# Two output channels in one pointwise product, parted by rounding

## The diff under test

A pointwise product now makes two output channels at once: the weights of the second are scaled by 1/1024 and added to those of the first, in float16. VectorE rounds the PSUM sum to the first channel's whole number (the rounding constant is chosen by parity), TensorE subtracts that number from PSUM, and VectorE adds the first from the rounded copy and the second from what is left, scaled by 1024. The float32 sum of squares is multiplied with a column of ones instead of being transposed and reduced. ScalarE copies the high half of the normalised chunk from `g_ring` instead of forming it again from `X`, and does so later in the step. Small setup tensors move into a part of `sq_sum`.

```diff
+PACK = 1024.0
...
 def product_step(q, u, m):
 
     if q < NI - 2 or (q < NI - 1 and u < NU - 1):
-        return STEPS * (q + 1) + 9 + 2 * KC * (u + 1) + m // 2 * 2
+        return STEPS * (q + 1) + 9 + 2 * KC * (u + 1) + 2 * m
     if q < NI - 1:
-        return STEPS * NI + 8 + m // 4
-    return STEPS * NI + 9 + KC * (u + 1) + m // 2
+        return STEPS * NI + 8 + m
+    return STEPS * NI + 9 + KC * (u + 1) + m
+
+
+def first_add_step(q, u, m):
+
+    step = product_step(q, u, m)
+    return step + (3 if step < STEPS * NI + 8 and m % 2 == 0 else 1)
...
+PAIRS = [(q, u, m) for q in range(NI) for u in range(NU) for m in range(KC)]
+PRODUCTS = by_step((product_step(*pair), pair) for pair in PAIRS)
+SPLITS = by_step((product_step(*pair) + 1, pair) for pair in PAIRS)
+FIRST_ADDS = by_step((first_add_step(*pair), pair) for pair in PAIRS)
+SECOND_ADDS = by_step((product_step(*pair) + 2, pair) for pair in PAIRS)
...
-        lower = sb("lower", [P, 2, BP], BF16)
+        lower = sb("lower", [P, 2, BP], FP16)
+        whole = sb("whole", [P, BP], FP16)
...
-        pw = sb("pw", [P, KC, C], FP8)
+        pw = sb("pw", [P, KC, 2, P], FP16)
...
-        minus16 = sb("minus16", [P, P], BF16)
+        minus16 = sb("minus16", [P, P], FP16)
+        ones16 = sb("ones16", [P, 1], FP16)
+        ones = sb("ones", [P, 1], FP32)
...
+        def scratch(at, *shape):
+
+            n = shape[0] * (shape[1] if len(shape) > 1 else 1)
+            flat = sq_sum[:, 1, at:at + n]
+            return flat.rearrange("p (a b) -> p a b", b=shape[1]) if len(shape) > 1 else flat
+
+        wd, wds = scratch(0, KC, 9), scratch(64, KC, 9)
+        bnv = scratch(128, 8, KC)
+        bn_a, bn_r, bn_q = scratch(192, 2, KC), scratch(200, 2, KC), scratch(208, 2, KC)
+        bn_s, bn_m = scratch(216, 2, KC), scratch(224, 2, KC)
+        d_n2, d_r, d_q, d_s = scratch(256, KC), scratch(264, KC), scratch(272, KC), scratch(280, KC)
+        overlap, nearest, odd_half = scratch(320, 2), scratch(328, 2), scratch(336, 2)
+        odd = scratch(344, 2)
+        pw_signs = mid[:, 0, 0:2].rearrange("p a h (b n) -> p (a h b) n", n=C)
+        sign_pairs = pw_signs.rearrange("p k (j r c) -> p (k j) r c", j=2, r=2)
+        sign_products = lower[:].rearrange("p a (b c) -> p (a b) c", c=P)
...
-                sp.wait_ge(out_ok, 2 + q * (2 * CS) + (2 * KC * (b % NU) + KC * (b // NU) + (i + 1) * n))
+                done = q * CS + KC * (b % NU) + 2 * (b // NU) + (i + 1) * n // 2
+                sp.wait_ge(first_ok, done)
+                sp.wait_ge(second_ok, done)
...
+            pool.wait_ge(weights_ok, 1)
+            pool.wait_ge(diag_ok, KC * 9)
...
             def high(g, k):
 
                 at_least(act, sim_ok, NT * (g - 1))
-                a.activation(g_hi[:, g % 2, k], X[:, slot(g), k, block_px(g)], ACT.Identity,
-                             bias=aff_g[:, slot(g), 1, k:k + 1],
-                             scale=aff_g[:, slot(g), 0, k:k + 1]).then_inc(hi_ok, 1)
+                act.wait_ge(g_ok, KC * g + k + 1)
+                a.activation(g_hi[:, g % 2, k], g_ring[:, k % 2], ACT.Copy).then_inc(hi_ok, 1)
...
-                at_least(act, pw_ok, 2 * KC * (q * NU + u - 1))
+                at_least(act, pw_ok, KC * (q * NU + u - 1))
...
                     norm_chunk(g + 1, t)
-                    high(g + 1, t)
                 for q, i in UNITS.get(step - 2, []):
                     mids(q, i, 1)
                     mids(q, i, 0)
                 if returned(step + 1):
                     g_again(*returned(step + 1))
                 if g + 1 < BLOCKS:
+                    high(g + 1, t)
                     square(g + 1, t)
...
+            v.tensor_scalar(bn_packed[:], bn_i[:, 1, :], PACK, None, ALU.mult)
+            v.scalar_tensor_tensor(pw[:].rearrange("p k j c -> p (k j) c"), sign_pairs[:, :, 1], 1.0 / PACK,
+                                   sign_pairs[:, :, 0], ALU.mult, ALU.add)
+            v.tensor_tensor(sign_products, sign_pairs[:, :, 1], sign_pairs[:, :, 0],
+                            ALU.mult).then_inc(overlap_in, 1)
+
+            def rounding_points():
+
+                dve.wait_ge(overlap_mm, 1)
+                then(v.tensor_scalar(overlap, pwp[0][:, 0:2], 0.5, None, ALU.mult))
+                then(v.tensor_scalar(nearest, overlap, ROUND, ROUND, ALU.add, ALU.subtract))
+                then(v.tensor_tensor(odd_half, overlap, nearest, ALU.subtract))
+                then(v.scalar_tensor_tensor(odd, odd_half, 4.0, odd_half, ALU.mult, ALU.mult))
+                v.tensor_scalar(round_at[:], odd, ROUND, None, ALU.add).then_inc(weights_ok, 1)
...
-                v.reduce_sum(n2[:, g % 2], misc[:].rearrange("p (t c) -> p t c", t=NT), AX.X).then_inc(norm_used, 1)
+                v.tensor_copy(n2[:, g % 2], misc[:, 0:NT]).then_inc(norm_used, 1)
...
-            def finish(q, u, m):
-
-                n = m % KC
-                dve.wait_ge(pw_ok, 2 * CS * q + 2 * KC * u + m + 1)
-                dve.wait_ge(bias_ok, q * CS + KC * u + n + 1)
-                xv = X[:, q % 2, n, px(u + m // KC * NU)]
-                v.scalar_tensor_tensor(xv, pwp[m % 2][:], bn_i[:, 1, n:n + 1], xv, ALU.mult,
-                                       ALU.add).then_inc(out_ok, 1)
+            def split_pair(q, u, m):
+
+                n, j = q * CS + KC * u + m, m % 2
+                dve.wait_ge(pw_ok, n + 1)
+                at_least(dve, first_ok, n)
+                at_least(dve, rest_ok, n)
+                v.tensor_scalar(whole[:], pwp[j][:], round_at[:, j:j + 1], round_at[:, j:j + 1], ALU.add,
+                                ALU.subtract).then_inc(whole_ok, 1)
+
+            def add_first(q, u, m):
+
+                n, k = q * CS + KC * u + m, 2 * (m % 2)
+                dve.wait_ge(whole_ok, n + 1)
+                dve.wait_ge(bias_ok, q * CS + KC * u + k + 1)
+                xv = X[:, q % 2, k, px(u + m // 2 * NU)]
+                v.scalar_tensor_tensor(xv, whole[:], bn_i[:, 1, k:k + 1], xv, ALU.mult,
+                                       ALU.add).then_inc(first_ok, 1)
+
+            def add_second(q, u, m):
+
+                n, k = q * CS + KC * u + m, 2 * (m % 2) + 1
+                dve.wait_ge(rest_ok, n + 1)
+                dve.wait_ge(bias_ok, q * CS + KC * u + k + 1)
+                xv = X[:, q % 2, k, px(u + m // 2 * NU)]
+                v.scalar_tensor_tensor(xv, pwp[m % 2][:], bn_packed[:, k:k + 1], xv, ALU.mult,
+                                       ALU.add).then_inc(second_ok, 1)
...
+            rounding_points()
...
-                for q, u, m in PRODUCTS.get(step - 1, []):
-                    finish(q, u, m)
+                for q, u, m in FIRST_ADDS.get(step, []):
+                    if (q, u, m) not in SPLITS.get(step, []):
+                        add_first(q, u, m)
+                for q, u, m in SPLITS.get(step, []):
+                    split_pair(q, u, m)
+                for q, u, m in FIRST_ADDS.get(step, []):
+                    if (q, u, m) in SPLITS.get(step, []):
+                        add_first(q, u, m)
+                for q, u, m in SECOND_ADDS.get(step, []):
+                    add_second(q, u, m)
...
-                    last = t_.transpose(misc[:, t * P:(t + 1) * P], sq_sum[:, g % 2, t * P:(t + 1) * P],
-                                        ident[:])
+                    last = t_.matmul(misc[:, t:t + 1], sq_sum[:, g % 2, t * P:(t + 1) * P], ones[:],
+                                     start=True, stop=True)
...
             def pointwise(q, u, m):
 
-                n = m % KC
+                n, j = q * CS + KC * u + m, m % 2
                 if m == 0:
                     pe.wait_ge(mid_ok, 2 * (q * CS + KC * (u + 1)))
-                pe.wait_ge(out_ok, 2 * CS * q + 2 * KC * u + m + 1)
+                at_least(pe, second_ok, n - 1)
                 for k in range(KC):
-                    last = t_.matmul(pwp[m % 2][:], pw[:, k, n * P:(n + 1) * P],
-                                     mid[:, u % 2, k, m // KC], start=(k == 0), stop=(k == KC - 1))
+                    last = t_.matmul(pwp[j][:], pw[:, k, j], mid[:, u % 2, k, m // 2], start=(k == 0),
+                                     stop=(k == KC - 1))
                 last.then_inc(pw_ok, 1)
 
+            def take_whole_off(q, u, m):
+                pe.wait_ge(whole_ok, q * CS + KC * u + m + 1)
+                t_.matmul(pwp[m % 2][:], minus16[:], whole[:], start=False, stop=True,
+                          skip_group_check=True).then_inc(rest_ok, 1)
+
+            pe.wait_ge(overlap_in, 1)
+            for j in range(2):
+                for k in range(KC):
+                    last = t_.matmul(pwp[0][:, j:j + 1], sign_products[:, 2 * k + j], ones16[:], start=(k == 0),
+                                     stop=(k == KC - 1))
+            last.then_inc(overlap_mm, 1)
...
+                for q, u, m in SPLITS.get(step, []):
+                    take_whole_off(q, u, m)
```

(55 more changed lines are left out.)

## The computation

```python
# layer 0: x + dictionary layer of the group-normalised x
f_norm = x / norm(x, axis=1);  d_norm = dict / norm(dict, axis=1)
sim = einsum('bchw,nc->bnhw', f_norm, d_norm)
apm, index = min and argmin of (1 - sim) * 0.5 over the 512 rows
out = where(apm < 0.625, dict[index], x)

# layer 1: x + binary convolution of the group-normalised x
out = conv3x3_depthwise(sign(x), sign(w_dw))
out = batchnorm(out, g1, b1, m1, v1)
out = conv1x1(sign(out), sign(w_pw))       # 512 x 512, sums of +1 and -1
out = batchnorm(out, g2, b2, m2, v2)
```

## The kernel as it stood

| | before |
|---|---|
| median of 3 runs | 2746.49 us (2745.39 to 2747.34) |
| profiled execution, and its span | 2746.04 us, 2744.2 us |
| PE (TensorE matmul) busy | 2662.0 us, 97% |
| DVE busy | 2357.2 us, 86% |
| ACT busy | 2192.9 us, 80% |
| POOL busy | 2189.1 us, 80% |
| TensorE clock granted | 0.999 of full speed |
| chain that ended last: PE, DVE | 85%, 7% |

### One profiled run, no edit

The page is one execution under the profiler, slowest core; times in us unless marked ns, Lnnn a source line. Parts: engine busy times, 40 slices in busy tenths (PEclk is TensorE's granted clock), DMA queues, the critical chain, the costliest instruction groups (busy, mean ns, idle before and its releaser), DMA issues.

```text
span 2744.2 us, 44488 instructions
## 1 busy us (share of the span) xinstructions
PE 2662.0 (97%) x13936; PEld 1383.1 (50%) x13936; DVE 2357.2 (86%) x5319; ACT 2192.9 (80%) x3270; POOL 2189.1 (80%) x2189
## 2 busy tenths in 40 slices
PE   3989999999999999999999999999999999999998
PEld 1444555555555555555555555555555555555543
DVE  6998888888888888889888888888888888877775
ACT  5788887887888888887888888788788788888865
POOL 2888878888888888878888888887888888888864
PEclk9999999999999999999999999999999999999999
DMA  8344565656656556655655655565665665644433
GB/s 299 97 134 136 196 205 201 209 183 223 206 188 224 200 188 215 211 196 198 208 201 201 225 189 202 202 211 187 219 213 180 213 214 188 217 152 146 139 115 139
DMA packets 244668, 526.21 MB, mean 192 GB/s; under 512 B 22209, under 2 KB 22209, under 8 KB 244418
## 3 DMA queue, kind: packets, MB, share of 16 engines
q1 hardware_dynamic: 201792, 389.07, 39.6%
q0 software_dynamic: 40960, 134.25, 16.2%
q10 hardware_dynamic: 1682, 0.04, 0.0%
HBM read 389.06 MB, written 135.27 MB: 191 GB/s over the span
## 4 chain that ended last, share of the span: by engine, by line
PE 85%; DVE 7%; DMA 2%; issue 2%; POOL 2%; ACT 2%; SPq 0%; ACTq 0%; DVEq 0%; POOLq 0%
PE dwp L938 17%; PE pwp L955 15%; PE sim L894 14%; PE sim L896 14%; PE sim L895 14%; PE back L918 7%; DMA x_next<-in_x 2%; PE dwp L945 2%; PE misc L880 2%; DVE bn L649 2%; PE misc L907 1%; DVE back L744 1%; DVE X L752 1%; POOL rows L427 1%; DVE X L768 1%
## 5 line engine op out<-in xcount | busy, mean ns | idle before, releaser
L894 PE MATMUL sim<-dT_hi,g_hi 128*128 128x512 f16 x2048 | 777.1, 379 | 13.8 <-POOL g_lo L394 8.6
L896 PE MATMUL sim<-dT_hi,g_lo 128*128 128x512 f16 x2048 | 777.3, 380 | 0.0
L895 PE MATMUL sim<-dT_lo,g_hi 128*128 128x512 f16 x2048 | 777.2, 380 | 0.0
L517 ACT ACTIVATE sq_ring<-X,aff_q 128x512 f32<-128x512 f32 x512 | 412.1, 805 | 448.8 <-POOL sq_sum L387 448.8
L427 POOL DMA_INDIRECT rows<-table,row_at x512 | 493.1, 963 | 286.8 <-DVE row_at L736 160.0
L394 POOL TENSOR_TENSOR g_lo<-g_ring,g_hi 128x512 f16<-128x512 f32 x512 | 594.2, 1161 | 152.3 <-ACT g_hi L510 148.8
L938 PE MATMUL dwp<-plane,diag 128*128 128x512 bf16 x2304 | 545.7, 381 | 5.8 <-POOL plane L417 5.6
L717 DVE MAX8 tops<-sim 128x8 f32<-128x512 f32 x512 | 356.2, 696 | 218.7 <-PE sim L896 217.5
L955 PE MATMUL pwp<-mid,pw 128*128 128x512 fp8e4 x2048 | 483.7, 379 | 0.1
L524 ACT ACTIVATE g_sel<-X,aff 128x512 f32<-128x512 f32 x512 | 411.2, 803 | 6.5 <-DVE back L744 6.5
L503 ACT ACTIVATE g_ring<-X,aff_g 128x512 f32<-128x512 f32 x512 | 411.7, 804 | 2.9 <-DVE aff_q L708 1.6
(11 more groups left out here) (93 smaller groups left out, 3104.3 us busy)
## 6 DMA issues: line engine op xcount, KB each, us to landing
x_next<-in_x SPq DMA_DIRECT2D x448, 256.0 KB, 5.7
X<-in_x SPq DMA_DIRECT2D x96, 1024.0 KB, 6.7
out<-X SPq DMA_DIRECT2D x96, 1024.0 KB, 6.0
X<-in_x SPq DMA_DIRECT2D x64, 512.0 KB, 5.7
out<-X SPq DMA_DIRECT2D x64, 512.0 KB, 3.6
rows<-table,row_at POOLq DMA_INDIRECT x512, 5.7
rows<-in_L_conv_negative_dict SPq DMA_DIRECT2D x1, 1024.0 KB, 6.1
X<-in_L_conv_w_pw SPq DMA_DIRECT2D x1, 1024.0 KB, 8.6
```

The costliest lines, as they stand in the source:

```text
L517: a.activation(sq_ring[:, k % 2], X[:, slot(g), k, block_px(g)], ACT.Square, bias=aff_q[:, slot(g), 1, k:k + 1], scale=aff_q[:, slot(g), 0 ...
L894: t_.matmul(sim[t % 2][:], g_h, dT_hi[:, k], start=(k == 0), stop=False)
L895: t_.matmul(sim[t % 2][:], g_h, dT_lo[:, k], start=False, stop=False)
L896: last = t_.matmul(sim[t % 2][:], g_l, dT_hi[:, k], start=False, stop=(k == KC - 1))
```

## Timing with the edit

Slower: a run takes 1.6% more time than it did.

The kernel after takes 2788.82 us (2786.74 to 2792.01), the kernel before on the same chip 2746.69 us: ratio 1.0156, 95% interval 1.0143 to 1.0169. The change made the kernel slower by 42 us, where 2672 us were forecast.

What follows compares the result with a forecast made beforehand. TensorE was taken to bound the kernel: 2746 - 166 us of matmuls + 56 us of norms = 2636 us; with a third of VectorE's added 110 us given back, 2672 us, range 2610 to 2740.

Steps and rivals of the forecast that it cites:

- TensorE bounds the kernel before: Steady stretch: TensorE is busy 997.86 of 1000 us at full clock, VectorE 883, so the number of TensorE passes counts.
- 768 matmuls fewer, 56 us more for the norms, so about 110 us off TensorE: TensorE: 768 fewer matmuls at 0.216 us, -166 us; norms +0.44 us in 128 blocks, +56 us; alone it ends near 2636 us.
- VectorE fills up, to 923 us where TensorE needs 960: VectorE: 256 more passes at 0.70 us, +180 us, less about 70 of norm reduction: +110 us, 40 in each 1000.
- A third of the 110 us is given back: Step-by-step handover of sim buffers, uneven new operations and later high halves return a third of VectorE's 110 us: about 2672 us.
- The high halves come later: ScalarE's order: the later high halves are one reason for giving back a third of 110 us, with no size of their own.
- The strongest way to the other side: Weight loads don't overlap, VectorE stalls TensorE 0.5 us in 512 steps: 2890 us at worst, about 2794 tempered; slower 0.18.
- the dear norms: Norm passes on TensorE at 1.6 us a block, +94 us, joined to a quarter of the stall for about 2794 us.

## Afterwards

### Why the prediction was wrong

The main cause: the change takes work from TensorE and gives VectorE more, and TensorE, which works through its list in a fixed order, now waits for VectorE's results: 43.1 of every 1000 us in the steady stretch, against 2.0 before. With one of VectorE's three operations on a pair cut to a single column, the kernel took 2710.2 us instead of 2788.8, and the waits fell to 20.3 us; with all three operations kept, but the first add always next to its rounding, it took 2745.4 us, and the waits fell to 25.3 us.

- *TensorE bounds the kernel before.* Right. With only the new norms and the copied high halves, which add 0.37 us of TensorE's time in each of 128 blocks (47 us), the kernel took 37 us more, although VectorE had less to do.
- *768 matmuls fewer, 56 us more for the norms, so about 110 us off TensorE.* Right in size: 768 matmuls of 0.216 us went, and the eight one-column passes hold the queue for 0.80 us, where 0.87 was estimated (without a row for it: the pair of passes that it read, 0.14 us, would make 0.56). TensorE's work in a block fell from 20.6 to 19.67 us, and with the pairs' adds spread evenly blocks of 19.6 to 19.7 us were measured.
- *VectorE fills up, to 923 us where TensorE needs 960.* Nearly right: 919 and 957 of 1000 us were measured. The estimate of 0.70 us a pass was a little low, as the rounding takes 0.80 us: 136 us of busy time came, 110 were forecast.
- *A third of the 110 us is given back.* This is the step that failed: 37 us were allowed for waits between the engines, and that size was a guess. An image takes 166.0 us where TensorE's own work is 157.4 (8 x 19.67), so 8.6 us an image, 129 us in fifteen, went to waits: all of the gain and 24 us more. VectorE was busy for 153 us of an image (0.919 x 166), so at TensorE's own pace it had 4 us to spare. The forecast saw the uneven step, in which three of the pairs' operations meet, but charged it as a small friction. With the choice of the rows in front of it, that step makes VectorE late; TensorE waits 0.34 us at the next rounding, and some steps on VectorE waits for TensorE. A second effect of the late first add wasn't seen: stores wait for it in the queue that also loads the next image, and VectorE waited 34.8 us in the run for chunks that came late. With the first add next to its rounding that wait was gone, TensorE's wait for the depthwise rounding fell from 24.3 to 6.5 us in 1000, that for the pairs' rounding from 10.6 to 0.9, and the kernel took 43 us less. How much of it each of the two is worth stays open.
- *The high halves come later.* Seen, but given no price. In the trace GpSimd's low half and its packing come later with them, and VectorE's choice of the rows, four columns wide, doesn't end before the packing ends. With the old norms, and with VectorE's statistics shortened by 137 us, the regular block kept its 20.1 to 20.2 us, so the amount of work on either engine doesn't set it. With the copy back in its place the kernel took 2772.0 us, and that block 19.87. So the place of the copy cost 17 us; that it acts in a loop through ScalarE, GpSimd and VectorE is read from the traces, and no run changed the packing alone.
- *The tail* (what follows the last image's sum) wasn't looked at. It lost 14 us against before instead of gaining. There a pair passes through TensorE, the rounding, two adds and back before the next pair's matmuls may start, 4.75 us a pair. With the second add moved ahead of the next rounding it took 2.17 us, and the kernel 2769.4 us.
- *The strongest way to the other side,* VectorE stalling TensorE in each of 512 steps, is what happened, at 0.22 us a step (43.1 us in the 193 steps of 1000 us) and without the dear norms that the forecast put beside it. That its 2794 us lie near the measured time is therefore in part luck: it had half of the stall and 94 us of norms that didn't come.

What stays open: the longer blocks. Eight regular ones would make 161.2 us, and an image takes 166.0. In one of the others VectorE waited 3.71 us for a streamed chunk of the next image, and TensorE 2.00 us for the rounding behind it; before, VectorE waited 25.7 us in all for such chunks and TensorE hardly waited for VectorE. With the first add next to its rounding the waits for chunks were gone, but an image still took 163.3 us, with blocks of up to 22 us. The single gains also aren't to be added: the early copy was worth 17 us alone and 15 us with the shorter statistics, and no other two were tried together.

### What to carry to other kernels

When work moves from the engine that bounds a kernel to one that is 88% busy, compare the two for each step of the schedule and not only for the whole: here the same work, moved by two steps, was worth 43 us. Look also for what waits for an operation that is put off, down to the queue of the stores and the loads behind them, and for whom the receiver shares something with; here a four-column operation was tied to GpSimd's timing. And price the drain by itself: a round trip between two engines that is hidden in the steady stretch is bare at the end.

### What the runs showed of the hardware

Two of VectorE's operations with two inputs in SBUF stood still while GpSimd's arithmetic ran: one on four columns took 1.03 us instead of 0.16 and ended with GpSimd's, and an add that took 0.75 us alone took 2.92 us, across two operations of GpSimd's. The adds that read one input from PSUM kept 742 ns. The Trainium skill, on the page "SBUF — State Buffer" (Who interferes with whom), says that a VectorE instruction with two SBUF inputs contends with a GpSimd instruction that reads SBUF, and that the order of issue decides who blocks. The traces agree for the four columns, where GpSimd's operation began first, and show more for the add: it lost its place a second time, to a GpSimd operation that began 1.12 us after it. Beside GpSimd's gather the same add was not held up (after, 0.73 us at 1642.62):

```profile
1642.37 1.00 POOL L457 DMA_INDIRECT rows<-table,row_at  x1 [0.76 <-DVE row_at L780]
```

The rounding with two constants read per partition took 804 ns, and the same operation from PSUM to float16 with immediate constants 674 ns.

The last 25 us of the change, busy time by engine and the granted clock:

```profile
2760.00:2785.00 25.00, 9.85 (x21) 2.46 (x21) 10.66 (x15) 0.00 (x0) 0.00 (x0) 0.50 0.38 142
```

TensorE was busy for 9.85 us and its granted clock was 0.50, which is 1.2 of 2.4 GHz; from the last depthwise matmul on it had waited more than 2 us for VectorE in front of each pair. The four matmuls of a pair took 1.66 us there (2761.25 to 2762.91), and 0.86 us in the steady stretch. With the shorter chain, where it waited 0.6 to 1.0 us a pair, they still took 0.87 us 11 us before the end (2761.10 to 2761.97); only the last pair was slow, with 1.48 us.
